# One head half's second aggregate moved forward, the tokens' transposes moved ahead of two weight units, and finer waits, in an attention and feed-forward kernel on eight cores

## The chip, the cores and the metric

The kernel runs on the 8 cores of one Trainium2 chip. Each core computes one of the 8 sequences of the batch, with no traffic between cores; all cores read the same feed-forward weights from memory. The time is that of the slowest core, in device microseconds, and the lower the better. Engines of a core: PE (TensorE, matmuls and transposes), DVE (VectorE), ACT (ScalarE), POOL (GpSimd), and SP (SyncE), which here only starts DMAs.

## The reference, cut to what matters

```
x = x + tanh(g_xattn) * autocorrelation(layernorm(x), ctx, ctx)      # [8, 256, 1024]
x = x + tanh(g_ffn)   * int8_ffn(layernorm(x))                       # I = 2752

autocorrelation: per head (8 heads of 128 columns):
    corr = ifft(fft(q) * conj(fft(k)))          over the 256 positions
    w, lag = top 11 of corr per column;  w = softmax(w)
    out[pos] = sum_i w_i * v[min(lag_i + pos, 255)]
int8_ffn: x = rmsnorm(x) * weight;  q = round(x / s), s = max|x| / 127 per token
    Wgq, Wuq, Wdq = rows of Wg, Wu, Wd rounded to int8 by their own max|row| / 127
    h = silu(q Wgq^T * scales) * (q Wuq^T * scales);  the same rounding of h
    out = q2 Wdq^T * scales
```

## The kernel before, in words

The transforms are matmuls with cosine and sine tables. The 8 heads are treated in two halves of 4 heads (512 columns), h = 0 ("first heads") and h = 1 ("second heads"). For each h: `spectra` (line 1177) gives the spectra of keys, shifted keys and queries; DVE multiplies them (`products`, line 843); `correlations` (PE, line 1193) goes back to lags; DVE finds the 11 largest (`largest`, `keep`); ACT does the exponentials and scales the weights (L694); PE transposes the weights (`weight_transposes`, L1208) and takes their spectrum (`weight_spectra`, L1215, four matmuls). DVE multiplies that spectrum with the held values' spectrum (`weighted`, L913), POOL multiplies it with the keys (`key_products`, L563) and with the held values (`held_products`, L570). `aggregate(h, t)` (PE, line 1218) then turns products into output rows: t = 0 takes 8 matmuls (L1224 and L1227, two hardware instructions per fp32 matmul are counted, so x8 and x8), t = 1 takes 5 (L1231 x8 and L1232 x2). DVE adds the result to x (`residual(h, t)`, L922) and takes statistics of it (L926).

Beside this, every engine works on the feed-forward weights, unit by unit: units 0 to 20 are blocks of gate and up rows with a half block as unit 21, units 22 to 29 blocks of the down matrix. SP loads a unit (`load`, L461), DVE takes the largest absolute value per row (L796) and its inverse (L819), POOL rounds to int8 (L536, two instructions), PE transposes (L1157, four transposes of packed words), ACT widens the result to bf16 in `wT` (L620). The calls `weights(n)` in each engine's program mean "go on until unit n - 1 is done"; each engine has its own list of such calls, written by hand between the attention's steps, so the order on each engine is fixed. SP loads a unit into one of 4 raw slots once POOL has rounded the unit that lay there.

The matmul results live in 4 banks (`work`), used round robin in the order of the list `WORK` (line 140); a use waits for the bank's previous user to have been emptied. Transposes go through another 4 banks (`slots`) in the order of the list `TRANSPOSED` (line 123), in which the transposes of the rounded tokens, `("q", 0)`, stand ahead of unit `Q_AFTER` = 12.

After the last residual, DVE computes the scales of the tokens (lines 984 to 1003, with two square roots by POOL, L590 and L595), ACT rounds the tokens (L737), PE transposes them (L1270), ACT widens them (L742), and PE starts `gate_up(i)` (L1287, 32 instructions for a pair of units). ACT then evacuates each pair of units (`Silu` L753, L757), and between the pairs it widens the transposed weights up to `TRANSPOSED_BY` (L620). PE, ACT, DVE and POOL all still work through the units 12 and on. POOL multiplies gate and up (L602) and rounds units up to `SCALED`. The last part is the down projection (L1318).

Of the kernel before, what the change touches and what calls it, by code (L numbers as in the profile page):

```python
# [18 lines left out]
P = 128  # L19
# [101 lines left out]
Q_AFTER = 12  # L121
# [12 lines left out]
def _two(*names):  # L134
# [7 lines left out]
        + [("corr", 1, 1), ("corr", 1, 0)] + [("agg", 0, 0)] + _two(("wt", 1),)  # L142
        + [("wf", 1, i) for i in range(4)] + [("agg", 0, 1), ("agg", 1, 0), ("agg", 1, 1)]
# [38 lines left out]
def program(nc, io, out):  # L182
    ctx = ExitStack()
    with ctx:
# [267 lines left out]
        def _(sp):  # L452
# [52 lines left out]
            swap_held(1)  # L505

# [16 lines left out]
        def _(pool):  # L523
# [23 lines left out]
            def fold_second():  # L547

                pool.wait_ge(ctx_in[1], 16)
                for dst, src, reader in ((kf, ck[:, 1], "ks"), (qf, qn, "q")):  # L550
                    if reader == "q":
                        pool.wait_ge(queries_done, 4)

                    full(pool, reader, 0, 1)
                    pool.tensor_tensor(dst[:, 0, :], src[:, 0, :], src[:, 1, :], ALU.add).then_inc(fold_done[1], 1)
                    pool.tensor_tensor(dst[:, 1, :], src[:, 0, :], src[:, 1, :], ALU.subtract).then_inc(fold_done[1], 1)
# [27 lines left out]
            weights(8)  # L584
            key_products(1)
            held_products(1)
            weights(12)
# [25 lines left out]
        def _(act):  # L613
# [115 lines left out]
            weights(5)  # L729
            normalise_weights(1)  # L730
# [47 lines left out]
        def _(dve):  # L778
# [64 lines left out]
            def products(h):  # L843

                if h == 1:

                    full(dve, "corr", 0, 0)
                for i in range(2):
                    full(dve, "q", h, i)
                b = work_use("q", h, 0)[0]  # L850
                queries = work[:, b:b + 2, :]
                for n in range(2):
                    if (n, h) == (1, 1):
                        dve.wait_ge(k_swapped, 32)
                    else:
                        for i in range(2):
                            wait_emptied(dve, ("k", "ks")[n], h, i)
                    dve.tensor_tensor(PT[:, n], queries, KS[h][:, n], ALU.mult).then_inc(products_done, 1)
                dve.wait_ge(products_done, 2 * (h + 1))
                for i in range(2):  # L860
                    dve.sem_inc(freed("q", h, i), 1)
# [74 lines left out]
            dve.wait_ge(stats_done, 4)  # L936
            for t in range(NT):
# [11 lines left out]
            for n in range(2):  # L949
# [3 lines left out]
            products(0)  # L953
# [4 lines left out]
            products(1)  # L958
# [45 lines left out]

            weights(Q_AFTER + GU_SLOTS)

# [121 lines left out]
        def _(pe):  # L1128
# [44 lines left out]
            def spectrum(name, first, src, h):  # L1173
                for i in range(2):
                    filled(pe.matmul(use(name, h, i), table(first, i), src[:, i, :], start=True, stop=True), name, h, i)  # L1175

            def spectra(h):
# [7 lines left out]
                pe.wait_ge(fold_done[h], 4)  # L1185
                spectrum("q", C_FWD, qf, h)
# [31 lines left out]
            def aggregate(h, t):  # L1218

                bank = use("agg", h, t)  # L1220
                if t == 0:
                    pe.wait_ge(weighted_done, 2 * (h + 1))
                    for j in range(4):
                        pe.matmul(bank, table(C_AGG, j), S1[h][:, j // 2, j % 2, :], start=(j == 0), stop=False)  # L1224
                    pe.wait_ge(key_prod_done, 2 * (h + 1))
                    for j in range(4):
                        mm = pe.matmul(bank, table(C_AGG, j), KS[h][:, j // 2, j % 2, :], start=False, stop=(j == 3))  # L1227
                else:
                    pe.wait_ge(held_prod_done, 2 * (h + 1))
                    for j in range(4):  # L1230
                        pe.matmul(bank, table(C_AGG, j), US[h][:, j // 2, j % 2, :], start=(j == 0), stop=False)  # L1231
# [58 lines left out]
            weights(Q_AFTER + 1)  # L1290
# [96 lines left out]
```

## Time and profile before

| what | value |
|---|---|
| runs, median (lowest to highest of 3) | 198.44 us (197.78 to 198.45) |
| the profiled execution's own time | 198.49 us |
| its span on the slowest core (core 1) | 196.7 us |
| spans of the eight cores | 193.1 to 196.7 us |
| PE, DVE, ACT, POOL busy | 79%, 79%, 56%, 59% of the span |
| chain of waits, by engine | PE 37%, DVE 28%, DMA 12%, ACT 12%, issue 5%, POOL 3% |
| moved by DMA | 40.29 MB, mean 205 GB/s |
| small loads on ACT's queue (q10) | 432 packets, 0.07 MB, 0.2% of the DMA engines' time |

The span runs from the first to the last instruction of core 1; the other 1.8 us of the 198.49 lie around it. Busy shares are means over stages with different limits, so the stages are read one by one from the timeline, the table by stretches and the chain of waits.

### The profile page before, as it was taken

To read this page: it belongs to the slowest core of one execution; us is meant where nothing else is said; L and a number is where in the kernel's file an instruction comes from. 1 tells how busy PE (TensorE), PEld (TensorE's weight loads), DVE (VectorE), ACT (ScalarE), POOL (GpSimd) and SP (SyncE) were. 2 spreads that over 40 slices of the span, in tenths; PEclk is the share of its full clock that TensorE was granted. 3 is DMA by queue.
4 is the path that set the end of the run, shared out by engine and by line. 5 is a ranking of instruction groups with operands and counts; after the bars stand their busy time and mean duration, and the time that the engine had idled before them with its cause. 6 is when DMAs were issued, how large, how long until landed. Compare 5 with 4: busy or idle time off the path is not lost.

```text
span 196.7 us, 2878 instructions; the slowest of 8 cores (193.1 to 196.7 us)
## 1 busy us (share of the span) xinstructions
PE 155.0 (79%) x1040; PEld 110.0 (56%) x1040; DVE 154.6 (79%) x243; ACT 110.4 (56%) x142; POOL 115.6 (59%) x107
## 2 busy tenths in 40 slices
PE   0078599569896799998059978979989946999994
PEld 0033394246642444445038966959868725888993
DVE  0088979999999925999897796597998889989353
ACT  2016227673435474104984999786195798707760
POOL 1001795019995369995469779598667904167800
PEclk9999879858998579988657996999999975699999
DMA  5899997794850895079708996967999570001032
GB/s 125 157 315 302 313 346 257 178 272 147 302 172 0 186 391 172 0 250 355 255 0 290 312 308 237 338 264 245 313 302 341 237 280 7 3 0 30 27 99 66
DMA packets 8781, 40.29 MB, mean 205 GB/s; under 512 B 1346, under 2 KB 3522, under 8 KB 5056
## 3 DMA queue, kind: packets, MB, share of 16 engines
q1 hardware_dynamic: 8336, 40.05, 63.9%
q8 instruction: 8, 0.13, 0.3%
q10 hardware_dynamic: 432, 0.07, 0.2%
q14 instruction: 5, 0.04, 0.1%
HBM read 37.49 MB, written 1.05 MB: 196 GB/s over the span
## 4 chain that ended last, share of the span: by engine, by line
PE 37%; DVE 28%; DMA 12%; ACT 12%; issue 5%; POOL 3%; SPq 1%; DVEq 0%; POOLq 0%
PE work L1318 13%; DVE am L796 10%; PE work L1287 8%; DMA raw<-in_wgu 7%; ACT wT L620 6%; DMA xl<-in_x 5%; PE work L1231 4%; PE work L1215 3%; POOL stage L536 2%; PE work L1227 2%; PE work L1224 2%; DVE region L1043 2%; DVE region L1016 2%; DVE region L883 2%; DVE M L878 1%
## 5 line engine op out<-in xcount | busy, mean ns | idle before, releaser
L796 DVE TENSOR_REDUCE am<-raw 128x2 f32<-128x2050 f32 (+2 forms) x28 | 67.1, 2396 | 2.2 <-DMA raw<-in_wgu 1.1
L536 POOL TENSOR_SCALAR stage<-raw,rw 128x1024 int8<-128x1024 f32 x43 | 48.4, 1141 | 26.5 <-DVE rw L819 26.4
L620 ACT ACTIVATE wT<-slots 128x2048 bf16<-128x2048 int8 (+1 forms) x22 | 39.7, 1839 | 19.7 <-PE slots L1157 16.8
L1287 PE MATMUL work<-region,wT 128*128 128x256 bf16 (+1 forms) x352 | 43.3, 283 | 1.4 <-ACT region L757 1.0
L1287 PEld LDWEIGHTS work<-region,wT 128*128 128x128 bf16 (+1 forms) x352 | 35.5, 102 | 7.7 <-ACT region L757 1.8
L1318 PE MATMUL work<-region 128*128 128x128 bf16 x352 | 26.1, 233 | 1.7 <-ACT region L770 1.7
L1318 PEld LDWEIGHTS work<-region 128*128 128x128 bf16 x352 | 23.0, 105 | 5.0 <-ACT region L770 2.4
L1175 PE MATMUL work<-region,const 128*128 128x512 f32 x28 | 16.3, 732 | 11.8 <-DVE region L840 11.8
L663 ACT ACTIVATE region<-work 128x512 f32<-128x512 f32 x18 | 10.5, 596 | 20.6 <-PE work L1175 15.4
L540 POOL TENSOR_SCALAR stage<-raw,rw 128x2560 int8<-128x2560 f32 x6 | 14.4, 2398 | 9.8 <-DVE rw L822 8.8
L1157 PE MATMUL slots<-ident,stage 128*128 128x128 f32 x86 | 14.9, 299 | 6.2 <-POOL stage L536 6.0
L602 POOL TENSOR_TENSOR region<-region 128x256 f32<-128x256 f32 x20 | 14.6, 739 | 7.4 <-ACT region L757 7.1
L631 ACT ACTIVATE region<-slots 128x2048 bf16<-128x2048 int8 x8 | 15.0, 1871 | 6.8 <-PE slots L1163 6.8
L1157 PEld LDWEIGHTS slots<-ident,stage 128*128 128x128 f32 x86 | 10.9, 152 | 12.1 <-POOL stage L536 3.6
L753 ACT ACTIVATE region<-region,am 128x256 f32<-128x256 f32 (+1 forms) x22 | 11.2, 510 | 11.0 <-DVE region L1016 9.6
L1175 PEld LDWEIGHTS work<-region,const 128*128 128x128 f32 x28 | 6.2, 236 | 19.3 <-DMA const<-in_fwd 11.1
L1016 DVE TENSOR_TENSOR region<-work,region 128x512 f32<-128x512 f32 x10 | 6.9, 691 | 8.5 <-PE work L1287 8.5
L1215 PE MATMUL work<-region,const 128*128 128x512 f32 x16 | 11.0, 852 | 0.0
L563 POOL TENSOR_TENSOR region<-region 128x1024 f32<-128x1024 f32 x4 | 9.4, 2364 | 1.9 <-ACT region L663 1.9
L840 DVE TENSOR_TENSOR region<-region 128x512 f32<-128x512 f32 x4 | 2.6, 689 | 9.7 <-DMA region<-in_ctx 9.7
L1096 DVE SCALAR_TENSOR_TENSOR region<-work,cols,const 128x128 f32<-128x128 f32 x16 | 5.0, 347 | 6.7 <-ACT const L663 4.4
L757 ACT ACTIVATE region<-work,am 128x256 f32<-128x256 f32 x20 | 9.9, 495 | 0.0
(115 smaller groups left out, 232.9 us busy)
## 6 DMA issues: line engine op xcount, KB each, us to landing
raw<-in_wgu SPq DMA_DIRECT2D x21, 1024.0 KB, 8.6
raw<-in_wd SPq DMA_DIRECT2D x6, 1376.0 KB, 7.9
region<-in_wd SPq DMA_DIRECT2D x2, 1376.0 KB, 10.3
region<-in_ctx SPq DMA_DIRECT2D x2, 512.0 KB, 9.6
xl<-in_x SPq DMA_DIRECT2D x2, 512.0 KB, 10.5
region<-region SPq DMA_DIRECT2D x4, 256.0 KB, 4.0
out<-xl SPq DMA_DIRECT2D x7, 128.0 KB, 1.9
region<-in_w_rms SPq DMA_DIRECT2D x1, 512.0 KB, 6.9
```

The source lines that it names most:

```text
L536: pool.tensor_scalar(to[:, g * D:(g + 1) * D], raw_gu(u)[:, g, :], rw[:, u, g:g + 1], QMAX, ALU.mult, ALU.mult).then_inc(rounded_by_pool, 1)
L540: pool.tensor_scalar(to[:, 0:WD_PACKED], src[:, 0:WD_PACKED], rw[:, u, 0:1], 1.0, ALU.mult, ALU.mult).then_inc(rounded_by_pool, 1)
L602: pool.tensor_tensor(hidden_tile(i), hidden_tile(i), gs[p % 2][:, i % 2, :], ALU.mult).then_inc(hidden_done, 1)
L620: act.activation(wT[:, u % WT_SLOTS].rearrange("p g (b e) n -> p (g b) e n", e=QUAD)[:, 0:blocks], slot_bytes(at, 0, blocks), ACT.Copy).th ...
L631: act.activation(quads[:, 0:4], slot_bytes(at, 0, 4), ACT.Copy).then_inc(slot_free, 1)
L753: act.activation(t, t, ACT.Silu, scale=am[0:n, i, 0:1]).then_inc(silu_done, 1)
L796: dve.tensor_reduce(am[:, u, 0:n], src, AX_X, ALU.max, apply_absolute_value=True).then_inc(row_max_done, 1)
L1157: mm = pe.transpose(dst[:, b, :], words[:, b * P:(b + 1) * P], ident[:, :])
L1175: filled(pe.matmul(use(name, h, i), table(first, i), src[:, i, :], start=True, stop=True), name, h, i)
L1215: filled(pe.matmul(use("wf", h, i), table(C_FWD, i % 2), WT[:, i // 2, :], start=True, stop=True), "wf", h, i)
L1287: mm = pe.matmul(bank[0:n, g * L:(g + 1) * L], w, qT[:, k, :], start=(k == 0), stop=(k == NK - 1))
L1318: mm = pe.matmul(work[:, b, t * P:(t + 1) * P], q2[0:n, i, t * P:(t + 1) * P], wdT[j % WDT_SLOTS][0:n, i, :], start=(i == 0), stop=(i == N ...
```

## The change

Five things are changed. (1) `("agg", 0, 1)` stands right behind `("agg", 0, 0)` in `WORK`, PE runs it behind unit 5, and DVE's `residual(0, 1)` stands right behind `residual(0, 0)`. With it PE's second weight transposes move ahead of unit 6, and unit 8 (on PE and POOL) ahead of the second heads' aggregates and products. (2) `aggregate` waits for each half of a product on its own. (3) `Q_AFTER` is 10 and a new `READY` is 12: PE and ACT treat units 10 and 11 behind the tokens, DVE and POOL still ahead of them. (4) The loads of the identity and of the two gates go from ACT's queue to SP's, the identity behind x and the gates behind the second `swap_held`; ACT's tanh moves behind unit 4. (5) For the first heads the odd half of the query's fold, spectrum, products and correlation comes first, each with its own wait, and DVE's mean and variance of the first token block come ahead of the second block's statistics.

```diff
-Q_AFTER = 12
+Q_AFTER = 10
+READY = 12
...
-        + [("corr", 1, 1), ("corr", 1, 0)] + [("agg", 0, 0)] + _two(("wt", 1),)
-        + [("wf", 1, i) for i in range(4)] + [("agg", 0, 1), ("agg", 1, 0), ("agg", 1, 1)]
+        + [("corr", 1, 1), ("corr", 1, 0)] + [("agg", 0, 0), ("agg", 0, 1)] + _two(("wt", 1),)
+        + [("wf", 1, i) for i in range(4)] + [("agg", 1, 0), ("agg", 1, 1)]
...  SP
+            sp.dma_start(ident[:, :], io["ident"]).then_inc(const_in, 16)
             sp.wait_ge(ctx_in[0], 16)
             load(0)
...
             swap_held(1)
+            for n, name in enumerate(("g_x", "g_f")):
+                sp.dma_start(gates[:, n:n + 1], io[name].partition_broadcast(P)).then_inc(gate_in, 16)
...  POOL
-            weights(8)
+            weights(9)
             key_products(1)
             held_products(1)
-            weights(12)
+            weights(READY)
...
-                weights(min(SCALED[p - 1], SCALED[-1] - 1) if p else Q_AFTER + GU_SLOTS)
+                weights(min(SCALED[p - 1], SCALED[-1] - 1) if p else READY + GU_SLOTS)
...  ACT
-            act.dma_start(ident[:, :], io["ident"]).then_inc(const_in, 16)
-            for n, name in enumerate(("g_x", "g_f")):
-                act.dma_start(gates[:, n:n + 1], io[name].partition_broadcast(P)).then_inc(gate_in, 16)
             keys(0)
             normalise_second()
-            act.wait_ge(const_in, 32)
-            act.wait_ge(gate_in, 32)
-            act.activation(tanhs[:, :], gates[:, :], ACT.Tanh).then_inc(gate_done, 1)
...
             weights(5)
+            act.wait_ge(gate_in, 32)
+            act.activation(tanhs[:, :], gates[:, :], ACT.Tanh).then_inc(gate_done, 1)
             normalise_weights(1)
...  DVE
+            def first_products():
+                for i in (1, 0):
+                    queries = full(dve, "q", 0, i)
+                    for n in range(2):
+                        wait_emptied(dve, ("k", "ks")[n], 0, i)
+                        dve.tensor_tensor(PT[:, n, i], queries, KS[0][:, n, i], ALU.mult).then_inc(products_done, 1)
+                dve.wait_ge(products_done, 4)
...
-            dve.wait_ge(stats_done, 4)
-            for t in range(NT):
+                dve.wait_ge(stats_done, 2 * (t + 1))
                 dve.bn_aggr(mv[:, t, :], bn[:, 0, t, :, :]).then_inc(mean_done, 1)
...
-            for n in range(2):
+            for n in (1, 0):
                 fold(qf, qn, n)
...
             residual(0, 0)
+            residual(0, 1)
             weights(9)
             weighted(1)
-            residual(0, 1)
-            weights(12)
+            weights(READY)
...
-            weights(Q_AFTER + GU_SLOTS)
+            weights(READY + GU_SLOTS)
...  PE
             def correlations(h):
-                pe.wait_ge(products_done, 2 * (h + 1))
                 for eo in (1, 0):
+                    pe.wait_ge(products_done, 6 if h else 2 if eo else 4)
...
                 if t == 0:
-                    pe.wait_ge(weighted_done, 2 * (h + 1))
                     for j in range(4):
+                        pe.wait_ge(weighted_done, 2 * h + j // 2 + 1)
                         pe.matmul(bank, table(C_AGG, j), S1[h][:, j // 2, j % 2, :], start=(j == 0), stop=False)
...  (the same with key_prod_done and held_prod_done)
             aggregate(0, 0)
+            weights(6)
+            aggregate(0, 1)
+            weight_transposes(1)
             weights(7)
-            weight_transposes(1)
             weight_spectra(1)
-            aggregate(0, 1)
-            weights(8)
+            weights(9)
             aggregate(1, 0)
             aggregate(1, 1)
             weights(Q_AFTER)
...
-            weights(Q_AFTER + 1)
+            weights(READY)
             for i in range(NI):
                 gate_up(i)
```

## Rows read from the trace of the kernel before

**Rows 1.** The chain of waits in order: start us, us, what.

```profile
67.03 5.94 PE work L1215 x8
72.97 3.43 PE work L1231 x8
...
98.25 2.07 ACT region L737 x2
```

**Rows 2.** The timeline, PE: start us, us, engine, line, operation, count, [idle before <-releaser].

```profile
53.00 3.67 PE L1224 MATMUL work<-region,const 128*128 128x512 f32 x8 [0.90 <-DVEq L916]
...
60.54 0.96 PE L1157 MATMUL slots<-ident,stage 128*128 128x128 f32 x6
...
65.07 1.97 PE L1208 MATMUL work<-ident,region 128*128 128x128 f32 x8 [2.78 <-ACT region L694]
...
68.80 0.34 PEld L1215 LDWEIGHTS work<-region,const 128*128 128x128 f32 x1 [0.52 <-issue]
...
77.54 3.60 PE L1224 MATMUL work<-region,const 128*128 128x512 f32 x8
...
85.08 4.38 PE L1231 MATMUL work<-region,const 128*128 128x512 f32 x8
...
89.28 1.22 PE L1232 MATMUL work<-region,const 128*128 128x512 f32 x2
```

**Rows 3.** The timeline, DVE.

```profile
26.64 2.29 DVE L796 TENSOR_REDUCE am<-raw 128x2 f32<-128x2050 f32 x1 [0.94 <-DMA raw<-in_wgu]
...
63.19 0.75 DVE L922 SCALAR_TENSOR_TENSOR xl<-work,tanhs,xl 128x512 f32<-128x512 f32 x1
...
64.70 2.27 DVE L796 TENSOR_REDUCE am<-raw 128x2 f32<-128x2050 f32 x1
...
67.09 2.27 DVE L796 TENSOR_REDUCE am<-raw 128x2 f32<-128x2050 f32 x1
...
73.11 2.35 DVE L913 TENSOR_TENSOR region<-region,work 128x1024 f32<-128x1024 f32 x2 [3.55 <-PE work L1215]
...
96.91 0.16 DVE L1001 TENSOR_TENSOR cols<-cols 128x2 f32<-128x2 f32 x1
```

**Rows 4.** The timeline, POOL.

```profile
67.34 2.21 POOL L536 TENSOR_SCALAR stage<-raw,rw 128x1024 int8<-128x1024 f32 x2 [5.59 <-DVE rw L819]
...
71.49 4.67 POOL L563 TENSOR_TENSOR region<-region 128x1024 f32<-128x1024 f32 x2 [1.94 <-ACT region L663]
...
80.77 9.76 POOL L536 TENSOR_SCALAR stage<-raw,rw 128x1024 int8<-128x1024 f32 x8
...
92.82 1.67 POOL L590 TENSOR_TENSOR cols<-cols,minus_half 128x2 f32<-128x2 f32 x1 [2.29 <-DVE cols L976]
...
95.17 0.70 POOL L595 TENSOR_TENSOR cols<-cols,minus_half 128x2 f32<-128x2 f32 x1 [0.40 <-DVE cols L993]
```

**Rows 5.** The table by stretches, core 1: busy time (count) per engine, PE clock, DMA.

```profile
60.00:63.00 3.00, 1.99 (x10) 1.05 (x8) 3.00 (x13) 0.90 (x1) 1.75 (x2) 0.81 0.00 0
...
65.00:67.00 2.00, 1.93 (x9) 1.64 (x9) 1.97 (x1) 0.61 (x2) 0.00 (x0) 0.50 0.87 164
```

**Rows 6.** The timeline, ACT, DVE and PE, behind the tokens' scales.

```profile
106.21 1.88 ACT L620 ACTIVATE wT<-slots 128x2048 bf16<-128x2048 int8 x1 [2.90 <-PE work L1287]
...
108.02 0.69 DVE L1016 TENSOR_TENSOR region<-work,region 128x512 f32<-128x512 f32 x1 [1.26 <-PE work L1287]
...
109.40 0.51 ACT L753 ACTIVATE region<-region,am 128x256 f32<-128x256 f32 x1
...
114.45 0.53 ACT L753 ACTIVATE region<-region,am 128x256 f32<-128x256 f32 x1
...
118.19 0.41 PE L1157 MATMUL slots<-ident,stage 128*128 128x128 f32 x2 [1.53 <-POOL stage L536]
...
119.67 3.30 PE L1287 MATMUL work<-region,wT 128*128 128x256 bf16 x16
...
123.25 1.91 PE L1287 MATMUL work<-region,wT 128*128 128x256 bf16 x16
```

More of the change, by code:

```diff
@@ L552, in fold_second @@
                         pool.wait_ge(queries_done, 4)
-                    full(pool, reader, 0, 1)
+                    full(pool, reader, 0, 0 if reader == "q" else 1)
                     pool.tensor_tensor(dst[:, 0, :], src[:, 0, :], src[:, 1, :], ALU.add).then_inc(fold_done[1], 1)
@@ L841, in fold, with second_products @@
                                   (ALU.add, ALU.subtract)[n]).then_inc(fold_done[0], 1)
-            def products(h):
-                if h == 1:
-                    full(dve, "corr", 0, 0)
-                for i in range(2):
-                    full(dve, "q", h, i)
-                b = work_use("q", h, 0)[0]
-                queries = work[:, b:b + 2, :]
-                for n in range(2):
[L853 to L859, printed above, removed]
-                for i in range(2):
-                    dve.sem_inc(freed("q", h, i), 1)
+            def first_products():
[5 more added lines that the diff above has]
+                dve.wait_ge(products_done, 4)
+                for i in range(2):
+                    dve.sem_inc(freed("q", 0, i), 1)
+            def second_products():
+                full(dve, "corr", 0, 0)
+                for i in range(2):
+                    full(dve, "q", 1, i)
+                b = work_use("q", 1, 0)[0]
+                queries = work[:, b:b + 2, :]
+                for i in range(2):
+                    wait_emptied(dve, "k", 1, i)
+                dve.tensor_tensor(PT[:, 0], queries, KS[1][:, 0], ALU.mult).then_inc(products_done, 1)
+                dve.wait_ge(k_swapped, 32)
+                dve.tensor_tensor(PT[:, 1], queries, KS[1][:, 1], ALU.mult).then_inc(products_done, 1)
+                dve.wait_ge(products_done, 6)
+                for i in range(2):
+                    dve.sem_inc(freed("q", 1, i), 1)
             def correlations(h):
@@ L948, in _ @@
             dve.wait_ge(queries_done, 2)
-            for n in range(2):
+            for n in (1, 0):
                 fold(qf, qn, n)
@@ L952, in _ @@
             weights(1)
-            products(0)
+            first_products()
             weights(3)
@@ L957, in _ @@
             keep(0)
-            products(1)
+            second_products()
             weights(7)
@@ L1171, in weights, with spectrum @@
                 done[0] = max(end, done[0])
-            def spectrum(name, first, src, h):
-                for i in range(2):
+            def spectrum(name, first, src, h, order=(0, 1)):
+                for i in order:
                     filled(pe.matmul(use(name, h, i), table(first, i), src[:, i, :], start=True, stop=True), name, h, i)
@@ L1184, in spectra @@
                     held(0)
-                pe.wait_ge(fold_done[h], 4)
-                spectrum("q", C_FWD, qf, h)
+                if h == 0:
+                    pe.wait_ge(fold_done[h], 3)
+                    spectrum("q", C_FWD, qf, h, (1,))
+                    pe.wait_ge(fold_done[h], 4)
+                    spectrum("q", C_FWD, qf, h, (0,))
+                else:
+                    pe.wait_ge(fold_done[h], 4)
+                    spectrum("q", C_FWD, qf, h)
             def held(h):
@@ L1221, in aggregate @@
                 if t == 0:
-                    pe.wait_ge(weighted_done, 2 * (h + 1))
                     for j in range(4):
+                        pe.wait_ge(weighted_done, 2 * h + j // 2 + 1)
                         pe.matmul(bank, table(C_AGG, j), S1[h][:, j // 2, j % 2, :], start=(j == 0), stop=False)
-                    pe.wait_ge(key_prod_done, 2 * (h + 1))
                     for j in range(4):
+                        pe.wait_ge(key_prod_done, 2 * h + j // 2 + 1)
                         mm = pe.matmul(bank, table(C_AGG, j), KS[h][:, j // 2, j % 2, :], start=False, stop=(j == 3))
                 else:
-                    pe.wait_ge(held_prod_done, 2 * (h + 1))
                     for j in range(4):
+                        pe.wait_ge(held_prod_done, 2 * h + j // 2 + 1)
                         pe.matmul(bank, table(C_AGG, j), US[h][:, j // 2, j % 2, :], start=(j == 0), stop=False)
```

## Prediction

> **What bounds the kernel now.** I read the page's chain of waits first, then the timeline of the stretch that the diff touches, engine by engine, then the table by stretches for the clock, and last the other cores' spans. In the chain the reader is to see that from 65 to 98 us the path is PE's work on the second heads: their weight transposes and spectra, then the first heads' second aggregate (3.43 us and two more instructions), then the second heads' two aggregates, then ACT, which widens four units before it can round the tokens [rows 1]. In PE's timeline, PE stands idle for 2.78 us ahead of the second weight transposes at 65.07, waiting for ACT's scaled weights, and the second heads' aggregates run from 77.54 to 90.50 [rows 2]: 26 instructions in 12.96 us, 0.498 each. The table by stretches shows three rates: one such fp32 instruction takes 0.43 us at clock 1.0 (3.43 us for 8), 0.525 at 0.81 (4.20 for 8), and 0.86 at 0.50, that is 1.2 of 2.4 GHz [rows 1, 2, 5]. DVE and POOL are nearly as late in this stretch: DVE has 3.55 us of slack ahead of `weighted(1)`, POOL 1.94 us ahead of `key_products(1)` [rows 3, 4].
>
> **The change, part by part.** All sums are made against the profiled execution's 198.49 us (span 196.7 on core 1 and 1.8 around it), which lies 0.05 above the median of the runs.
>
> *Aggregate (0,1) into PE's gap.* The gap is 2.78 us, the aggregate's 10 instructions take 4.3 us at clock 1.0 or 5.25 at 0.81. The clock there is 0.81 [rows 5], so I take 5.25. Unit 5's four transposes, the first four of the six at 60.54, end near 61.2; the aggregate ends at 66.5 (65.5 at clock 1.0). The second weight transposes start 1.4 later than before, but without the fall to 0.50 they and the spectra (1.97 and 5.94 us before [rows 1, 2]) take some 1.1, 0.5 for unit 6 and 4.2: they end at 72.3 where they ended at 72.97. That alone is 0.7, and not what decides.
>
> *What is late next: DVE.* `residual(0, 1)` now makes DVE wait from 64.70 to 66.6 for that aggregate. Behind it on DVE are units 7 and 8, and POOL, PE and `weighted(1)` wait for these. The residual with its statistics takes 1.51 (63.19 to 64.70), two units 2 x 2.39 = 4.8 [rows 3]: unit 8's inverse is there at 72.9, not at 69.5. `weighted(1)` starts at 72.9 to 73.0 against 73.11: DVE's slack has eaten the gain. PE and POOL must now also have unit 8 ahead of the second heads' products: POOL rounds it in 2.21 [rows 4], to 75.2, and PE starts `aggregate(1, 0)` at 75.3 (74.2 where the moved aggregate ran at full clock) instead of 77.54.
>
> *PE's clock.* Between 72.3 and 75.3 PE has only eight short transposes, each pair waiting for POOL. The trace has the same pattern ahead of unit 17: a pause of 1.53 us, two transposes, a pause, two more, and then 16 matmuls in 3.30 us that take 1.91 otherwise [rows 6]. So the clock falls to 0.50 at the start of the aggregates. For how long: at least 3.3 us by that row; at most 6.9, from the stretch behind 65.07, where the 1.97 us of transposes and 5.8 of the 8 spectrum instructions, (5.94 - 3.44) / 0.43, ran at half rate. The shorter row is the nearer pattern; I take 4.0. The end of the last aggregate is 75.3 + 4.0 + (26 - 4.0 / 0.86) x 0.498 = 89.9, against 90.50: **-0.6**. With 3.3 it is 89.6, with 6.9 it is 91.2, and without a fall 88.2.
>
> *POOL.* Its key and held products took 9.28 us (71.49 to 80.77) and now start at 75.2, so they end at 84.5; units 9 to 11 add 3 x 2.44 [rows 4]: POOL is free at 91.8. Before, the first square root was issued at 92.82 and DVE's variance is now there at 92.2, so POOL is in time. If the last aggregate came much earlier, POOL would be the bound: the second root takes 0.70, so the earliest end of the first is 92.5 where it was 94.49, and no more than 2.0 can be gained here.
>
> The first root took 1.67, the second 0.70 [rows 4]. The Trainium skill (SBUF — State Buffer, Who interferes with whom) says that a VectorE instruction with two SBUF inputs and a GpSimd instruction that reads SBUF lock each other out, the later one waiting for the whole of the earlier. By that rule the first root waits for DVE's `(x - mean) * weight` and POOL may come about 1.0 late for nothing, which is what the cap of 2.0 supposes; if 1.67 were the root's own price the cap would be 1.0.
>
> *Per-half waits.* For (0,0) nothing moves: PE waits there for the bank that DVE frees behind both halves (the row at 53.00 names that release [rows 2]). For the second heads unit 8's rounding at 75.2 comes after both halves of `weighted(1)` have begun to land, the key halves are there at 77.5 and 79.9, the held ones at 82.2 and 84.5, each before PE reaches it. Cost and gain 0; if PE ran unslowed they would cover up to 1.
>
> *Tokens ahead of units 10 and 11.* The token scales were ready at 97.07, ACT began to round at 98.25, since it was still widening four units [rows 1, 3]. Now one unit is left: **-1.1**. But two widenings of 1.88 now come behind the tokens. ACT has a pause of 2.90 us there, waiting for the first gate-up, and the first Silu started at 109.40 though DVE's gate result was there at 108.71 [rows 6]. Units 10 and 11 fit in the pause and the first pair starts at about 108.95 on the old scale (PE transposes unit 12 between the first two gate-ups, 0.2 later for DVE). Between the first and the second pair ACT then has units 12, 13 and 14 instead of 13 and 14: one more, 1.88 - 0.45 = **+1.4**. It matters because ACT has no pause there: the pairs start at 109.40 and 114.45 with nothing between but two units and four evacuations; POOL's product, then the rounding of unit 17, then PE wait for the second pair. Bounds: 0 if DVE or POOL turn out the later ones, 1.9 if the first pair gains nothing. PE's transposes at the tokens (four more at the low clock, 0.9) replace a wait for POOL's rounding of unit 12; 0, at most +0.5.
>
> *The start.* The queue of small loads took 0.2% of the DMA engines' time, 0.4 us, ahead of ctx and x; the identity stays ahead of unit 0, only the gates leave. DVE gets x up to 0.3 earlier, and loses 0.15 to 0.3 by the new order of the statistics. The four half products cost some 0.25 more than two whole ones. All this stands ahead of a wait of 0.94 for unit 2's load [rows 3], which covers it; what is left is the load that lands earlier: **-0.15** (from -0.4 to +0.3). PE's first correlation waits for POOL's unit 0, not for the products. Gates and tanh: SP issues them at 51 us, when it waits for the mask until 63; the tanh is needed at 63.19. Cost 0; a table load of about 1.3 us, were one needed, still fits ACT's pause of 2.4 ahead of the second normalisation.
>
> **Sum.** -0.15 - 0.6 - 1.1 + 1.4 = -0.45: 198.49 - 0.45 = 198.04, and 198.0 as the forecast.
>
> **Rivals.** *A. PE keeps its clock.* For it: the sparse stretch has transposes in it. Against: the row ahead of unit 17. The aggregates end at 88.2, POOL then caps the gain at 2.0: -0.15 - 2.0 - 1.1 + 1.4 = -1.85, **196.6**. *B. ACT's extra unit is absorbed* (DVE and PE are the later ones behind 109 us). For it: DVE waits for PE at 108.02. Against: pairs with no pause on ACT. -0.15 - 0.6 - 1.1 = -1.85, **196.6** too. *C. Slower: ACT's backlog lengthens PE's pause ahead of unit 17.* Place: the second Silu pair, POOL's product, unit 17. The pause of 1.53 grows by up to 1.4, and the clock, which on core 1 falls there for 16 matmuls, stays low for the next 16 as well, 3.30 instead of 1.91 [rows 6]: +1.4. Sum -0.45 + 1.4 and, since a longer low stretch at the aggregates comes with it (91.2 instead of 89.9), +1.3 at most: +0.95 to +2.25, **199.9**. It decides once the pair comes later by more than the tokens came earlier. The slowest of eight cores counts, which favours it. *D. The change's main move does nothing*, PE's start being held by DVE and POOL at 77.5: 198.6.
>
> **Chances.** Forecast with D 0.40, A 0.24, B 0.13, C 0.23. A measurement of this kernel can tell about 0.5% (1.0 us) from no change. Faster by more than that: A and B, 0.37; within it 0.40; slower 0.23. The forecast's own range is 197.5 to 199.2. For 8 in 10 I reach to A and B at the low end, a little beyond for a faster moved aggregate, and to the lower half of C: 196.2 to 199.8.
>
> **What would show it.** On the changed profile's slowest core: the moved aggregate's end at 65.5 to 66.6; `weighted(1)` with no wait for PE, right behind unit 8; `aggregate(1, 0)` starting at 74 to 75.5, its first instructions at clock 0.50; the last aggregate ending at 89.6 to 91.2; the token rounding within 0.1 of the scales; ACT's second Silu pair 6.4 to 6.6 behind the first instead of 5.05. I am wrong if PE shows clock 1.0 or 0.81 at 75 (A), if the pair distance stays near 5 (B), if `weighted(1)` still waits for PE, or if POOL's first root is late behind units 9 to 11.

## The result, and the profile after

The changed kernel takes 196.11 us (median of 4 runs, 195.44 to 197.24) against 198.44 (median of 4, 197.78 to 198.87): 0.9887 of it, with a 95% interval of 0.9849 to 0.9925. It is faster by about 1.1%, where 198.0 and no measurable change was forecast, and 0.1 us below the low end of the widest range, 196.2 to 199.8. Later comparisons gave 0.9846, 0.9841 and 0.9906. Executions in which two or more cores stood at clock 0.80 while the others stood near 0.90 are left out of every ratio below, which leaves one run of q12_again and of split11w and none of split11, whose seven took 201.4 to 203.2 us.

In the profiled executions the slowest core stood 3.6 us over the fastest before and 1.7 after. That is partly luck: in the other three executions of the changed kernel the distance was 1.9 to 4.0 us.

The profiled execution took 195.44 us, its slowest core is core 0. DVE's timeline there shows the start (columns as in [rows 3]):

```profile
10.02 1.29 DVE L943 BATCH_NORM_STATS2 bn<-xl 128x6 f32<-128x512 f32 x2 [4.50 <-DMA xl<-in_x]
...
24.02 2.27 DVE L796 TENSOR_REDUCE am<-raw 128x2 f32<-128x2050 f32 x1
...
27.85 1.41 DVE L886 MAX8 M<-region 128x8 f32<-128x256 f32 x4
...
63.47 0.75 DVE L930 SCALAR_TENSOR_TENSOR xl<-work,tanhs,xl 128x512 f32<-128x512 f32 x1 [1.20 <-PE work L1246]
...
69.77 2.35 DVE L921 TENSOR_TENSOR region<-region,work 128x1024 f32<-128x1024 f32 x2
```

Unit 2 starts at 24.02 with no wait for its load, against 26.64 in [rows 3], and the first MAX8 (the instruction that finds the 8 largest values of a row) comes at 27.85 where core 1 of the kernel before had it at 30.48. Core 1 of the changed kernel still waits for that load, which now lands about 1.1 us earlier than on the same core before, and it has its MAX8 at 29.36:

```profile
25.51 2.29 DVE L796 TENSOR_REDUCE am<-raw 128x2 f32<-128x2050 f32 x1 [1.19 <-DMA raw<-in_wgu]
```

Further down on core 0 stand the two steps the prediction did foresee: DVE waits 1.20 us for the moved aggregate, and `weighted(1)` (L921) follows unit 8 with no wait for PE.

PE's timeline on core 0:

```profile
58.19 4.30 PE L1245 MATMUL work<-region,const 128*128 128x512 f32 x8
62.33 1.02 PE L1246 MATMUL work<-region,const 128*128 128x512 f32 x2
...
72.54 3.60 PE L1238 MATMUL work<-region,const 128*128 128x512 f32 x8
```

The moved aggregate fills the old gap, the second heads' aggregates start at 72.54 (77.54 in [rows 2]), and here PE's clock stays at 1.0 through the sparse stretch of eight short transposes ahead of them. On core 2 it doesn't (0.67 in the mean from 72.4 to 77.5), and the first eight instructions take 5.29:

```profile
72.45 5.29 PE L1238 MATMUL work<-region,const 128*128 128x512 f32 x8
77.58 3.60 PE L1241 MATMUL work<-region,const 128*128 128x512 f32 x8
```

POOL, core 0, shows the new wait: the first root follows three roundings with no idle, and DVE had waited 1.69 for it ([rows 4] had POOL idle 2.29 ahead of it).

```profile
81.44 8.52 POOL L540 TENSOR_SCALAR stage<-raw,rw 128x1024 int8<-128x1024 f32 x6
89.93 0.70 POOL L594 TENSOR_TENSOR cols<-cols,minus_half 128x2 f32<-128x2 f32 x1
```

ACT, core 0, has three units between its first two Silu pairs, 6.81 us apart where they were 5.05 [rows 6]:

```profile
93.25 2.19 ACT L737 ACTIVATE region<-region,cols 128x1024 int8<-128x1024 f32 x2 [5.87 <-DVE cols L1008]
...
104.58 0.51 ACT L753 ACTIVATE region<-region,am 128x256 f32<-128x256 f32 x1 [1.30 <-DVE region L1023]
...
111.39 0.52 ACT L753 ACTIVATE region<-region,am 128x256 f32<-128x256 f32 x1
```

From the slowest core before (core 1) to the slowest after (core 0), the changed kernel is 2.63 us earlier at the first MAX8, 3.86 at the end of the first root, 4.87 at the tokens and 4.83 at the first Silu pair, but only 3.06 at the second pair, 2.02 at the first down-projection matmul, and 3.1 at the end. More than half of what was gained up to the tokens is lost behind them.

### The profile page after: what moved, and what is told of

Its sections match the earlier page's. It is cut to its first block, busy times and chain, and to the rows that moved or that the text cites. A ratio compares the mean times of both kernels' runs of the same rounds, so it can differ in the third digit from the quotient of the medians.

```text
span 193.6 us, 2881 instructions; the slowest of 8 cores (191.9 to 193.6 us)
## 1 busy us (share of the span) xinstructions
PE 151.3 (78%) x1040; PEld 106.8 (55%) x1040; DVE 155.8 (80%) x245; ACT 110.2 (57%) x142; POOL 115.5 (60%) x107
## 4 chain that ended last, share of the span: by engine, by line
PE 39%; DVE 29%; POOL 11%; issue 10%; ACT 5%; DMA 4%; SPq 0%; DVEq 0%; POOLq 0%; ACTq 0%
PE work L1333 12%; DVE am L796 10%; PE work L1302 9%; POOL stage L540 7%; DMA xl<-in_x 4%; PE slots L1164 3%; PE work L1229 3%; PE work L1245 2%; DVE region L1023 2%; PE work L1241 2%; PE work L1238 2%; PE work L1213 2%; DVE region L1050 2%; POOL region L567 1%; ACT region L757 1%
## 5 line engine op out<-in xcount | busy, mean ns | idle before, releaser
L796 DVE TENSOR_REDUCE am<-raw 128x2 f32<-128x2050 f32 (+2 forms) x28 | 67.1, 2395 | 1.2 <-DVE region L849 0.2
L540 POOL TENSOR_SCALAR stage<-raw,rw 128x1024 int8<-128x1024 f32 x43 | 49.4, 1164 | 28.7 <-DVE rw L819 28.6
L1302 PE MATMUL work<-region,wT 128*128 128x256 bf16 (+1 forms) x352 | 44.5, 286 | 1.0 <-ACT region L757 1.0
L1333 PE MATMUL work<-region 128*128 128x128 bf16 x352 | 25.1, 228 | 1.7 <-ACT region L770 1.6
L1182 PE MATMUL work<-region,const 128*128 128x512 f32 x28 | 17.1, 763 | 10.7 <-DVE region L840 10.7
L1333 PEld LDWEIGHTS work<-region 128*128 128x128 bf16 x352 | 22.2, 102 | 4.8 <-ACT region L770 2.4
L1164 PE MATMUL slots<-ident,stage 128*128 128x128 f32 x86 | 16.1, 311 | 8.4 <-POOL stage L540 8.4
L606 POOL TENSOR_TENSOR region<-region 128x256 f32<-128x256 f32 x20 | 14.6, 740 | 9.2 <-ACT region L757 8.9
L1164 PEld LDWEIGHTS slots<-ident,stage 128*128 128x128 f32 x86 | 11.5, 159 | 15.2 <-issue 5.8
L544 POOL TENSOR_SCALAR stage<-region,rw 128x2560 int8<-128x2560 f32 x2 | 4.8, 2398 | 8.3 <-DVE rw L822 8.3
L567 POOL TENSOR_TENSOR region<-region 128x1024 f32<-128x1024 f32 x4 | 9.4, 2366 | 0.0
L574 POOL TENSOR_TENSOR region<-region 128x1024 f32<-128x1024 f32 x4 | 9.3, 2362 | 0.0
```

Of the source, the lines that this page charges most:

```text
L540: pool.tensor_scalar(to[:, g * D:(g + 1) * D], raw_gu(u)[:, g, :], rw[:, u, g:g + 1], QMAX, ALU.mult, ALU.mult).then_inc(rounded_by_pool, 1)
L544: pool.tensor_scalar(to[:, 0:WD_PACKED], src[:, 0:WD_PACKED], rw[:, u, 0:1], 1.0, ALU.mult, ALU.mult).then_inc(rounded_by_pool, 1)
L567: pool.tensor_tensor(KS[h][:, k], KS[h][:, k], WS[h], ALU.mult).then_inc(key_prod_done, 1)
L796: dve.tensor_reduce(am[:, u, 0:n], src, AX_X, ALU.max, apply_absolute_value=True).then_inc(row_max_done, 1)
L1164: mm = pe.transpose(dst[:, b, :], words[:, b * P:(b + 1) * P], ident[:, :])
L1302: mm = pe.matmul(bank[0:n, g * L:(g + 1) * L], w, qT[:, k, :], start=(k == 0), stop=(k == NK - 1))
```

## Experiments

The slowest core alone is a matter of luck at several places, so each kernel is read at the same points on all eight cores and the medians are shown. Each number is a start in a core's timeline or a difference of two: x = DVE's first statistics, max = the first MAX8, agg = the end of PE's last aggregate, tok = ACT's first rounding of the tokens, pair = between the first two Silu pairs, down = the first down-projection matmul. "Clock" is the mean over the cores. Groups 2 to 5 ran on four different chips. In groups 2 and 5 the profiled executions stood at 0.79 to 0.81, and the kernel before takes 206.5 us there; they are compared only among themselves.

```
group kernel          clock    x    max  agg-max tok-max  pair  down-pair2   ratio to before (95%)
1     before           0.88  10.78 29.80  59.34   66.95   5.05    48.25
1     after            0.89  10.07 28.55  57.92   65.87   6.81    49.76     0.9887 (0.9849 to 0.9925)
2     undo_front       0.81  10.52 29.33  60.55   67.22   6.81    51.95     0.9914 (0.9883 to 0.9945)
2     undo_halves      0.80  10.14 29.31  60.03   66.88   6.81    51.96     0.9946 (0.9920 to 0.9972)
2     undo_agg         0.80   9.95 28.01  60.88   67.38   6.81    51.96     0.9921 (0.9896 to 0.9945)
2     undo_q           0.80   9.97 28.94  61.60   68.12   5.05    51.97     0.9848 (0.9821 to 0.9875)
3     after_again      0.91  10.04 28.31  56.49   64.39   6.81    48.25     0.9846 (0.9744 to 0.9949)
3     q12_again        0.90  10.08 28.20  56.56   64.38   5.05    49.02     (one run)
3     only_q           0.90  10.71 30.17  57.40   66.18   6.81    50.21     1.0100 (0.9859 to 1.0342)
3     split11          0.88   9.70 27.98  56.56   64.88   5.05    49.24     (none)
4     after_third      0.91   9.72 28.07  56.56   64.40   6.81    48.23     0.9841 (0.9788 to 0.9895)
4     only_start       0.89   9.66 28.05  57.64   66.42   5.05    49.59     0.9882 (0.9831 to 0.9932)
4     only_agg         0.91  10.75 30.50  57.13   64.25   5.05    48.97     0.9922 (0.9894 to 0.9950)
4     split11w         0.92   9.95 28.57  56.56   63.29   5.05    48.75     (one run)
5     after_fourth     0.80   9.90 28.48  60.77   67.44   6.81    51.95     0.9906 (0.9873 to 0.9939)
5     undo_front2      0.81  10.89 29.51  60.08   66.92   6.81    51.94     0.9910 (0.9874 to 0.9946)
5     undo_halves2     0.80   9.91 29.51  60.03   66.88   6.81    51.95     0.9948 (0.9921 to 0.9976)
5     split11w_again   0.79  10.10 28.62  61.15   67.65   5.05    51.96     0.9835 (0.9792 to 0.9877)
```

**The start.** Edit of undo_front and undo_front2, on the changed kernel:

```diff
-            sp.dma_start(ident[:, :], io["ident"]).then_inc(const_in, 16)
...  (behind swap_held(1))
-                sp.dma_start(gates[:, n:n + 1], io[name].partition_broadcast(P)).then_inc(gate_in, 16)
...  (ACT, first instructions; the tanh behind normalise_second again)
+            act.dma_start(ident[:, :], io["ident"]).then_inc(const_in, 16)
+                act.dma_start(gates[:, n:n + 1], io[name].partition_broadcast(P)).then_inc(gate_in, 16)
```

> The changed kernel with the identity, the gates and the tanh put back on ACT's queue at the start. Theory S (the small loads delay x, and x is on the path at the start): the median of the eight cores' first statistics instruction goes back from 10.1 to about 10.8 us, the first heads' first MAX8 from 28.5 to 29.0 to 29.3, and the time is 0.4 to 0.8 us over the changed kernel's 196.1. Rival S0 (the differences at the start are luck of one execution, the cover of unit 2's load holds, as the prediction had it): x comes within 0.3 us of the changed kernel and the time stays at 196.1 +- 0.4.

> The changed kernel with the small loads and the tanh back on ACT's queue. Theory S1 (each half of the start's change is worth about the same, since x comes 0.7 us earlier and the slowest core gains most): first statistics at 10.5 to 10.8 in the median, first MAX8 0.6 to 1.2 later than in after_fourth, time 0.6 to 1.5 us over it. Rival S2 (the halves carry all of it): first MAX8 within 0.3, time within 0.4.

undo_halves and undo_halves2 put back the whole folds and products, and the statistics' order:

```diff
-            for n in (1, 0):
+            for n in range(2):
                 fold(qf, qn, n)
...
-            first_products()
+            products(0)
...
-                    pe.wait_ge(products_done, 6 if h else 2 if eo else 4)
+                pe.wait_ge(products_done, 2 * (h + 1))      (ahead of the loop)
```

> The changed kernel with whole folds and products for the first heads and the old order of the statistics. Theory H (five of eight cores waited 0.5 to 1.6 us for the query spectra ahead of the first products, and the halves take that wait away): the wait for PE returns, the first MAX8 moves from 28.5 to about 29.2 in the median, the time is 0.5 to 0.8 us over 196.1. Rival (unit 2's load or PE's correlation is the later one anyway): MAX8 moves by less than 0.2 and the time by nothing.

> The changed kernel without the halves of the first heads. Theory S1: DVE waits 1.2 to 1.5 us for PE's query spectra ahead of the first products on most cores, first MAX8 0.6 to 1.2 later than in after_fourth, time 0.6 to 1.3 us over it. Rival S3 (the small loads carry all of it): first MAX8 within 0.3, time within 0.4.

Measured: the first MAX8 is at 28.0 to 28.9 in the eleven profiles of kernels that have both parts, at 29.3 and 29.5 without the loads' move, at 29.3 and 29.5 without the halves, and at 29.8 to 30.5 with neither (before, only_q, only_agg). Each part is worth about 1.0 us there beside after_fourth (28.48), and 0.4 to 1.3 beside the other two of group 2. In x itself the loads' move is worth 0.4 to 1.1. In time, without halves the kernel is 0.9948 of before where after_fourth is 0.9906, 0.9 us of 206.5; the intervals overlap at the edge. Without the loads' move it is 0.9910, no difference that the time can tell; the gain of that part is shown at x and the MAX8 and only there.

What the halves take away stands in DVE's timeline of undo_halves2, core 0: unit 0's inverse is done at 19.5, and DVE then waits 1.14 us for PE's second query spectrum.

```profile
20.65 2.36 DVE L858 TENSOR_TENSOR region<-work,region 128x1024 f32<-128x1024 f32 x2 [1.14 <-PE work L1175]
```

The kernel before has the same wait on five of its eight cores (0.38 to 1.53 us), on core 0 of 1.40:

```profile
20.67 2.36 DVE L858 TENSOR_TENSOR region<-work,region 128x1024 f32<-128x1024 f32 x2 [1.40 <-PE work L1175]
```

The start alone, on the kernel before (the three edits above the other way round):

```diff
+            sp.dma_start(ident[:, :], io["ident"]).then_inc(const_in, 16)
+            first_products()
+                dve.wait_ge(stats_done, 2 * (t + 1))
```

> The kernel before with only the parts of the change that act ahead of 30 us: small loads behind x, the first heads by halves, the order of the statistics. Theory S (the start was mis-sized in the prediction, 0.15 us where it is 1.2 to 1.8, and nothing behind it swallows the gain): the first MAX8 1.2 to 1.8 us earlier in the median of the cores than in the kernel before, and the time 1.0 to 1.8 us below it (0.991 to 0.995). Rival (the gain is given back at the second heads' correlation or at the pause ahead of unit 17): first MAX8 early, time within 0.5 us.

0.9882 of before, 2.3 us (1.3 to 3.4 by the interval, from two runs), more than was expected: nothing behind the start swallows the gain. The first MAX8 is 2.45 us earlier than in only_agg, which has the old start and ran on the same chip.

**The moved aggregate.** undo_agg on the changed kernel (the bank list and POOL's `weights(9)` go back with it); only_agg is the same edit the other way on the kernel before:

```diff
-            residual(0, 1)
             weights(9)
             weighted(1)
+            residual(0, 1)
...  PE
-            weights(6)
-            aggregate(0, 1)
-            weight_transposes(1)
             weights(7)
+            weight_transposes(1)
             weight_spectra(1)
-            weights(9)
+            aggregate(0, 1)
+            weights(8)
```

> The changed kernel with the second aggregate of the first heads, its residual, and units 6 and 8 back in the old order. Theory A (the moved aggregate is the main gain, 2.7 us at the aggregates' start, of which POOL's root and the pause ahead of unit 17 give back about half): the last aggregate ends 1.5 to 2.5 us later in the median, the tokens are rounded 1.0 to 2.0 later, the time is 197.3 to 198.0. Rival (POOL holds the first root anyway, so the move gives nothing): tokens within 0.4, time 196.1 to 196.5.

> The kernel before with only the moved aggregate, residual and units. Theory A (the move is worth 1.0 to 2.0 us at the tokens where PE's clock is at 1.0, and 0.3 where the chip holds it at 0.81): tokens later than the first MAX8 by 65.0 to 66.0 instead of 66.8 at clock 0.87 or more, by 67.0 or more at 0.81; time 0.992 to 0.998. Rival (as the prediction had it, the clock's fall at the aggregates eats the move): tokens at 66.5 or later at any clock, time 0.998 to 1.002.

At clock 0.90 the move alone brings the tokens 2.2 us closer to the first MAX8 than only_start, which has the old order and the same chip (64.25 against 66.42), and the time to 0.9922, 1.5 us. At clock 0.80 it brings nothing, against what undo_agg was expected to show: 60.88 without the move and 60.77 with it for the aggregates' end, 67.38 and 67.44 for the tokens. PE's rows there show why. On core 3 of after_fourth (first) the aggregates start at 74.52 and run at 0.81; on core 2 of the same execution (second) the clock falls first and the eight instructions take 5.68 instead of 4.38:

```profile
74.52 4.38 PE L1238 MATMUL work<-region,const 128*128 128x512 f32 x8
```

```profile
76.19 5.68 PE L1238 MATMUL work<-region,const 128*128 128x512 f32 x8
```

The end of the aggregates behind the MAX8 is 60.0 to 60.1 on the four cores of the first kind and 61.5 to 62.1 on the four others (undo_agg: 60.0 to 61.3, and no fall on any core). At the higher clock a fall costs up to 1.7 us, 5.29 against 3.60. The 26 instructions of the second heads' aggregates take 13.1 to 13.8 us on the four cores of the changed kernel where the clock fell, 12.4 on the four others, and 12.7 to 13.0 in the kernel before.

**The tokens.** undo_q and q12_again are one kernel, the changed one with Q_AFTER = 12; only_q is the kernel before with Q_AFTER = 10 and READY = 12.

```diff
-Q_AFTER = 10
+Q_AFTER = 12
...
-            weights(READY)
+            weights(READY + 1)
             for i in range(NI):
```

> The changed kernel with the tokens' transposes ahead of unit 12 again (units 10 and 11 ahead of the tokens on PE and ACT). Theory Q (with the aggregates early and unit 8 ahead of them, ACT has only three units between 85 and 91 us and is done before the token scales at 93, so the move of the tokens buys nothing and only costs the extra unit between the first two Silu pairs): tokens at the same time within 0.3, the distance of the first two pairs back from 6.8 to 5.05, gate-up 6 earlier by 1.5, no longer pause ahead of unit 17, the time 194.6 to 195.4. Rival Q0 (ACT is late for the tokens as before by 1.0 us and the move pays for its backlog): tokens 1.0 later, time 196.1 +- 0.4.

> The changed kernel with the tokens' transposes ahead of unit 12 again, now beside the changed kernel. Theory Q (the move of the tokens costs, because the extra unit between the first two Silu pairs is dearer than ACT's lateness for the tokens): 0.3 to 1.2 us below the changed kernel of the same chip. Rival Q0 (the two cancel): within 0.3 us of it.

> The kernel before with Q_AFTER = 10 alone. Theory Q: the tokens are rounded 0.5 to 1.1 us earlier, the second Silu pair comes 0.3 to 1.2 us later relative to the same core's unchanged time; the sum is 0 to +1.0 us over the kernel before. Rival (the pair distance is absorbed behind 109 us): 0.6 to 1.1 us below the kernel before.

> The changed kernel itself, beside the next three on one chip, as their measure. Both theories: 0.988 to 0.990 of the kernel before.

In the kernel before ACT is still widening when the token scales are there, and rounds the tokens 0.3 to 1.1 us behind them on the eight cores of group 1. That is what the move was to take away. But only_start, which has the old order, isn't late at clock 0.89: on every core ACT has widened the same four units and then waits 1.0 to 1.2 us for the scales.

```profile
94.64 2.19 ACT L736 ACTIVATE region<-region,cols 128x1024 int8<-128x1024 f32 x2 [1.01 <-DVE cols L1007]
```

So only_q has the tokens 0.8 us closer than the kernel before (66.18 against 66.95), but only 0.2 closer than only_start (66.42), whose clock is nearer its own. On the changed kernel the move brings nothing at the tokens at clock 0.90 (64.39 with it, 64.38 without), since ACT is on time without it too, and 0.7 us at 0.80.

Its price comes behind the tokens. The two pairs are 1.76 us further apart and the first comes 1.4 earlier, so the second comes 0.3 to 0.4 later behind the tokens. Then comes unit 17, for which PE waits about 2.6 us and not 1.5 or less. Core 0 of the changed kernel (first) and core 1 (second) show what hangs on it:

```profile
115.12 0.66 PE L1164 MATMUL slots<-ident,stage 128*128 128x128 f32 x2 [2.63 <-POOL stage L540]
...
116.60 3.62 PE L1302 MATMUL work<-region,wT 128*128 128x256 bf16 x16
...
120.87 2.27 PE L1302 MATMUL work<-region,wT 128*128 128x256 bf16 x16
```

```profile
116.05 0.41 PE L1164 MATMUL slots<-ident,stage 128*128 128x128 f32 x2 [2.65 <-POOL stage L540]
...
117.33 1.91 PE L1302 MATMUL work<-region,wT 128*128 128x256 bf16 x16
```

On core 1 the clock holds, on core 0 it has fallen to 0.50 ahead of the first transposes. Every core of before, after, after_again, q12_again, only_q, after_third, only_start and only_agg has one of three ways from the second pair to the down projection: 48.2 to 48.3 us where the clock held, 49.6 to 49.8 where it fell at or behind the transposes, and 50.6 to 50.8 where it fell ahead of them. The medians in the table only count which kind of core is more frequent in one execution, so their difference of 0.77 (49.02 and 48.25) is not a gain of the move. The dearest kind stands on 6 of the 32 cores of the four profiles with the long pause and on none of the 32 with the short one, and both in after and in after_again it is the slowest core. The longest way from the tokens to the down projection in an execution is 66.9 to 68.9 with the move and 66.1 to 67.1 without; at clock 0.80 it is 69.7 to 71.8 in the six profiles with it and 69.4 and 69.5 in the two without (undo_q, split11w_again).

The times agree with that. At clock 0.80 undo_q is at 0.9848 (0.9821 to 0.9875), where after_fourth has 0.9906 (0.9873 to 0.9939) and undo_agg, on undo_q's own chip, 0.9921 (0.9896 to 0.9945): without the move the kernel is 1.2 to 1.5 us faster. At 0.90 there is one run of q12_again, 195.31 against 195.67 and 195.72, 0.4 us, which proves nothing alone. only_q's two runs can't tell either, as on one core of the profiled one x came at 14.06, over 2 us behind the next.

**POOL's roots, and the lock.** split11, on the changed kernel, moves both roots ahead of unit 11's rounding and sets Q_AFTER to 11; split11w adds one wait:

```diff
-Q_AFTER = 10
+Q_AFTER = 11
...  POOL
-            weights(READY)
+            weights(READY - 1)
             pool.wait_ge(var2_done, NT)
...
             pool.tensor_tensor(r2, ms2, minus_half[:, :], ALU.pow).then_inc(rms_root_done, 1)
+            pool.wait_ge(round_scale_done, 1)     (split11w only)
+            weights(READY)
...  PE: weights(READY + 1) ahead of gate_up; ACT: unit 12 ahead of the first pair
```

> The changed kernel with Q_AFTER = 11, POOL's two roots ahead of unit 11's rounding, unit 12 transposed ahead of the first gate-up and widened ahead of the first Silu. Theory P (POOL's three units ahead of the roots hold the token scales back by 1.5 to 2.5 us in the changed kernel where PE's clock is high, less where it is low): tokens 0.5 to 2.5 us earlier, the pair distance back at about 5.1, the time 1.0 to 2.5 us below the changed kernel of the same chip. Rival (PE's last aggregate bounds the scales): tokens within 0.4 us, only the pair distance gains, 0.3 to 1.2 us.

> The kernel split11 (Q_AFTER = 11, POOL's roots ahead of unit 11, unit 12 early) with POOL's rounding of unit 11 held until the token scales are done. Theory L (two of DVE's small products of scales took 0.84 and 1.06 us in split11 because POOL's rounding held them up, 0.16 each otherwise): both back at 0.15 to 0.2, tokens 1.4 to 1.7 us earlier than in split11, the time 1.0 to 2.5 us below the changed kernel of the same chip. Rival (those two were long for another reason): both stay above 0.8.

> The changed kernel itself once more, as the measure of the next three on this chip: 0.984 to 0.990 of the kernel before by both theories.

> The changed kernel, as the measure of the next three on this chip: 0.984 to 0.989 of the kernel before.

> The best version once more, for its interval: 0.964 to 0.975 of the kernel before, tokens 0.7 to 1.2 us earlier behind the first MAX8 than in after_fourth, first Silu pairs 5.05 apart.

In split11 both roots ended 1.1 us sooner behind the MAX8 than in after_again, but the tokens didn't come earlier (64.88 against 64.39). DVE's and POOL's timelines, core 0, show two of DVE's smallest instructions stretched:

```profile
90.46 2.22 POOL L540 TENSOR_SCALAR stage<-raw,rw 128x1024 int8<-128x1024 f32 x2
```

```profile
90.73 0.84 DVE L1004 TENSOR_TENSOR cols<-cols 128x2 f32<-128x2 f32 x1
91.61 1.06 DVE L1006 TENSOR_TENSOR cols<-cols 128x2 f32<-128x2 f32 x1
```

They end at 91.57 and 92.67, just when the two roundings of unit 11 end that POOL had begun at 90.46 (2.22 for both). All eight cores show the same. With that rounding held back they are short again on all cores of split11w; core 0:

```profile
90.95 0.15 DVE L1005 TENSOR_TENSOR cols<-cols 128x2 f32<-128x2 f32 x1
```

and the tokens are 1.6 closer than in split11, 1.1 closer than in the changed kernel of the same chip. split11w took 191.28 us in its one run, where the kernel before took 197.7 to 198.7 and the changed kernel 194.2 to 195.5.

At clock 0.80 this gain isn't there: the tokens of split11w_again are at 67.65 and not earlier than in after_fourth (67.44), where 0.7 to 1.2 us were expected. Its time is 0.9835 (0.9792 to 0.9877), beside 0.9906 for the changed kernel and 0.9848 for undo_q, whose POOL works as in the changed kernel. So there the gain over the changed kernel can be that of the pairs 5.05 apart alone. The expected 0.964 to 0.975 was reached only by the single run (191.28 / 198.3 = 0.965).

## Why the prediction was wrong

**The start: the step that failed.** The sum had -0.15 with -0.4 as its bound; only_start measured 2.3 us in time, and at the first MAX8 the start was worth 1.25 us (before against after) to 2.45 (only_agg against only_start). Three things went wrong. The cover, unit 2's wait of 0.94 for its load, was read on core 1 alone. That core's x was the latest of all (11.71 against a median of 10.78), and it never waited for the query spectra, while five others did, and they would have shown the halves' gain. On core 1 itself the cover held, but the load behind it, which the sum had land 0.15 earlier, landed about 1.1 us earlier in the profiled execution. And the small loads' price was taken as their share of the DMA engines' time, 0.4 us; with them moved x came 0.4 to 1.1 us earlier.

**The aggregates: places right, price wrong.** The new bound named (DVE's units 7 and 8, then POOL's rounding of unit 8) is what the trace shows: the moved aggregate's end, the missing wait of `weighted(1)` and the start of `aggregate(1, 0)` all come as worked out, once 2.6 us for the start on that core are taken off (75.2 for 75.3). The term of -0.6 had the clock fall on every core and 14.6 us for the 26 instructions. It fell on four of eight, and they took 13.1 to 13.8 there. Rival A was right for the other half, with 12.4. POOL's root then bound the scales, the last of the prediction's own signs of being wrong: it ended 3.86 earlier in all on the slowest core, 1.23 of it beyond the start's 2.63, where A's cap allowed 2.0. The cap was too wide since it had 2.44 us for each of the three roundings, which took 2.84.

**The tokens: read on the worst core, and counted twice.** The -1.1 was core 1's; the eight cores of the kernel before were 0.3 to 1.1 late, and those of only_start, at the higher clock, not at all. With the aggregate moved and unit 8 ahead of the last aggregates ACT's backlog is gone anyway, so the term could not be added to the aggregates' term: only_agg, without the tokens' move, has them at 64.25, after_third with it at 64.40.

**ACT's extra unit: +1.4 for the slowest core was right in kind and too low.** The pairs are 6.81 apart instead of 5.05. In the medians the first comes earlier, which leaves 0.2 to 0.4 us from the tokens to the second pair (0.9 from before to only_q). From the slowest core before to the slowest after there is no such help (4.87 us gained at the tokens, 3.06 at the second pair). Rival C asked for a longer low clock ahead of unit 17 and priced it at 1.4. It is there, 1.0 us over the cores whose clock fell in the kernel before (50.74 against 49.70) and 2.5 over those where it held, but on one core in eight of the changed kernel. The time is that of the slowest core, and there it counts. C's sign was wrong all the same, since it stood on the same sum with a start worth 0.15.

So the forecast of almost no change was a start far too small beside a gain at the tokens that holds, minus a loss behind them that holds too. How these share out exactly stays open: the slowest core also gained 1.0 us in the down projection, which nothing here explains.

**The per-half waits** changed no start of `aggregate(0, 0)`. For the second heads the prediction let them cover up to 1 us if PE ran unslowed, and that is seen: in only_agg, which hasn't got them, PE waits for whole products and the aggregates end at 57.13, in after_third at 56.56; the tokens gain nothing by it. The tanh ran at 58.29 for 0.19 us with no table load, as worked out.

## What to carry to other kernels

Read the covering wait on every core before costing an edit at nothing: the slowest core may be slow for a reason that hides precisely the wait which the edit removes. Gains on one path are not a sum: when two edits both relieve the same late engine, one of them is worth nothing, and its side effects remain. Medians over the cores show where time goes, but the time is that of the slowest core, so look at the longest way too: here it showed the price of a part that the medians called free. And an engine that finishes early starts its next work early, and can then stand in another engine's way; one wait brought split11's tokens 1.6 us closer.

## What the runs showed of the hardware

A DVE tensor_tensor of 128x2 elements, both operands in SBUF, took 0.84 and 1.06 us while POOL rounded a unit, and 0.15 when it didn't; it ended when the POOL instruction did. The same lock held the first root to 1.67 when DVE's long subtraction ran (0.70 otherwise, so 1.67 is not the root's own price), and stretched that subtraction from 1.28 to 1.97 us on core 0 of the changed kernel, and to 2.17 on core 3, when POOL was rounding. This is the rule of the Trainium skill (SBUF — State Buffer, Who interferes with whom) that the prediction cited, seen from its other side: the trace agrees, and here it was DVE's 0.15 us that waited.

Small loads can cost more than their bytes: with three of them, 432 packets and 0.07 MB in all, moved from ACT's queue at the start to SP's behind x, x came 0.4 to 1.1 us earlier on the chips measured. Whether the order or the other queue does it was not separated.

The same kernel before stood at clock 0.80 and 206.5 us on two of the chips used and near 0.88 to 0.90 and 198.4 us on the others. Where it was 0.80 the reordering of PE's work was worth nothing, while the halves' gain stayed. That it is the chip and not the time of the measurement is not shown.

A sparse stretch on PE, eight short transposes with waits between them, was followed by a fall of the clock on some cores of an execution and not on others (four of eight in after), at 1.3 us for eight fp32 instructions from 0.81 (5.68 against 4.38) and 1.7 from 1.0 (5.29 against 3.60).
